# One score limit instead of a shift per row, values stored once, and a projection with eight buffers

**Profiler page.** The page is one execution under the profiler, slowest core; times in us unless marked ns, Lnnn a source line. Parts: engine busy times, 40 slices in busy tenths (PEclk is TensorE's granted clock), DMA queues, the critical chain, the costliest instruction groups (busy, mean ns, idle before and its releaser), DMA issues. The chain is left out here.

```text
span 10486.6 us, 532353 instructions
## 1 busy us (share of the span) xinstructions
PE 10080.8 (96%) x215026; PEld 5342.0 (51%) x215026; DVE 9417.9 (90%) x10074; ACT 10050.9 (96%) x7611; POOL 8162.7 (78%) x4159
## 2 busy tenths in 40 slices
PE   6699999999899999999989999999998999999998
PEld 3355555555455555555545555555554555555555
DVE  8699999999889999999989999999988999999997
ACT  6699999999899999999989999999998999999996
POOL 4488888888678888888858888888886888888884
PEclk9799999999999999999999999999999999999999
DMA  8311111111211111111121111111111111111113
GB/s 263 111 39 39 40 40 39 38 40 40 77 34 38 40 40 40 38 40 40 40 72 39 40 40 40 39 40 40 40 54 58 39 40 40 39 39 40 40 39 93
DMA packets 326850, 531.78 MB, mean 51 GB/s; under 512 B 40035, under 2 KB 282218, under 8 KB 319978
## 3 DMA queue, kind: packets, MB, share of 16 engines
q1 hardware_dynamic: 326762, 530.47, 15.2%
HBM read 437.44 MB, written 92.87 MB: 51 GB/s over the span
## 5 line engine op out<-in xcount | busy, mean ns | idle before, releaser
L842 POOL TENSOR_TENSOR arena<-arena 128x832 f32<-128x832 f32 x4096 | 8044.9, 1979 | 2051.6 <-ACT arena L822 1925.7
L765 DVE TENSOR_TENSOR arena<-scores,arena 128x832 f32<-128x832 f32 x9216 | 8817.5, 1019 | 838.4 <-PE scores L691 837.8
L816 ACT ACTIVATE arena<-arena 128x2496 f32<-128x2496 f32 (+2 forms) x3072 | 7279.1, 2369 | 0.0
L691 PE MATMUL scores<-queries,keys 75*32 75x512 bf16 (+1 forms) x106496 | 7042.6, 340 | 64.9 <-DVE arena L765 4.5
L712 PE MATMUL acc<-arena,values 128*9 128x208 f32 x106496 | 7004.1, 339 | 6.3 <-ACT arena L816 4.5
L691 PEld LDWEIGHTS scores<-queries,keys 75*32 75x32 bf16 x106496 | 2410.3, 95 | 2743.4 <-DVE arena L765 791.5
L822 ACT ACTIVATE arena<-scores 128x832 f32<-128x832 f32 x4096 | 3677.1, 942 | 24.7 <-PE scores L691 24.7
L712 PEld LDWEIGHTS acc<-arena,values 128*9 128x9 f32 x106496 | 2660.3, 90 | 1982.1 <-issue 54.3
L669 PE MATMUL scores<-ident,nat 128*128 128x128 f32 x384 | 61.1, 333 | 178.3 <-DVE nat L746 177.2
L233 POOL TENSOR_TENSOR arena<-nat,arena 128x1024 bf16<-128x1024 f32 x52 | 110.8, 2131 | 144.4 <-ACT arena L315 144.4
L755 DVE COPY attended_sb<-acc 105x208 f32<-105x208 f32 x512 | 187.0, 365 | 22.5 <-PE acc L712 22.5
(11 more groups left out here) (78 smaller groups left out, 727.7 us busy)
## 6 DMA issues: line engine op xcount, KB each, us to landing
keys<-qk_pieces SPq DMA_DIRECT2D x1536, 156.0 KB
queries<-qk_pieces SPq DMA_DIRECT2D x1536, 39.0 KB
values<-values SPq DMA_DIRECT2D x512, 117.0 KB, 4.9
qk_pieces<-arena SPq DMA_DIRECT2D x13, 3072.0 KB, 14.8
attended<-attended_sb SPq DMA_DIRECT2D x2048, 7.3 KB
values<-arena SPq DMA_DIRECT2D x26, 1152.0 KB, 7.1
nat<-in_adj SPq DMA_DIRECT2D x16, 1663.5 KB, 17.6
arena<-attended SPq DMA_DIRECT2D x26, 576.0 KB, 4.1
```

Of the source, the lines that this page charges most:

```text
L691: last = nc.tensor.matmul(scores[QR * c:QR * (c + 1), path.slot(t), a:a + w], keys[b][:, path.tile[t] * P + QR * c:path.tile[t] * P + QR * ...
L765: nc.vector.tensor_tensor(xd[:, path.buffer(b, t), :], scores[:, path.slot(t), 0:W], bias[:, path.tile[t], :], ALU.add).then_inc(biased, 1)
L816: nc.scalar.activation(e, e, ACT.Exp).then_inc(exped, 1)
L842: nc.gpsimd.tensor_tensor(e[:, :], e[:, :], bias[:, path.tile[t], :], ALU.mult).then_inc(factored, 1)
```

**Starting point.**

- median of three runs: 10489.29 us
- profiled execution, its own time: 10488.37 us
- profiled execution, span: 10486.6 us
- TensorE, ScalarE, VectorE, GpSimd busy, share of span: 96%, 96%, 90%, 78%
- last tile's last VectorE step in the preparation: 262.2 us
- load of the norms issued: 285.1 us
- last attended batch copied out: 10367.1 us
- first load of the projection issued: 10373.8 us

**Computes.**

```python
h = jnp.maximum(_layernorm(x, axis=-1), 0.0)        # x: 3327 x 128
q = (h @ Wq.T).reshape(d, n, 8)                     # d = 128 slices, n = 3327, 8 features
k = (h @ Wk.T).reshape(d, n, 8)
v = (h @ Wv.T).reshape(d, n, 8)
a = jnp.einsum('dnh,dmh->dnm', q, k) * d ** -0.5
a = jax.nn.softmax(a + adj + adj, axis=2)           # adj: 3327 x 3327
out = jnp.einsum('dnm,dmh->dnh', a, v).reshape(n, 8 * d)
return x + out @ Wo.T
```

**Patch.**

- One limit for all query rows takes the place of a shift per row. VectorE keeps the running maximum and minimum of every coordinate of the first bf16 pieces; after the last tile it takes the larger magnitude, squares it, sums over the 8 features, and takes the largest, for q and for k. The root of their product, times a factor for rounding, is the limit. It is written once into the spare rows of both query buffers. The norm store, the reload, the shift pieces and their load in each batch are gone. The choice of path compares the product of these bounds.
- The values are stored once; the shifted copy is made inside DRAM, two slices at a time, during the first part of the attention.
- The clip is a Relu in ScalarE's copy of the transposed tile, the square passes on ScalarE are gone, and the copy of the values moves from VectorE to ScalarE. The statistics use bn_stats and bn_aggr in two chunks, the first of four tiles. x and the weights load in another order. TensorE makes 14 transposes of the identity before the first weights arrive, and its loop over pairs is unrolled.
- The projection has eight buffers for heads, x and results, with x on semaphores of its own; Wo and the first three tiles of heads load during the last batches of the attention.

```diff
+ROUNDING = 1.02
+LIMIT = 220
+WARM = 14
...
+RINGS = 8
+EARLY_PAIRS = (3 * P * P) // (2 * N) + 1
...
+        early = Early(wo, nat[1][:, 0:H * P],
+                      [nat[0][:, 0:VC * P], nat[0][:, VC * P:2 * VC * P], nat[1][:, H * P:(H + VC) * P]],
+                      sem("wo_loaded"), [sem(f"heads_loaded{b}") for b in range(RINGS)])
+        attend(nc, sem, early, adj, qk_d, shift_d, v_d, o_d, bias, nat + nat_more, keys, queries, values, xd, xg, attended, ident,
                small, flag, scores, banks, flatp, acc)
...
+            load_x(0, EARLY // 2, x_loaded[0])
+            for m in range(3):
+                load_w(m)
+            load_x(EARLY // 2, PAIRS - 1, x_loaded[1])
...
-                sp.dma_start(norm_rows[bass.ds(pair * P, P), :],
-                             norm[b][:, 0, :, :].rearrange("p a g -> p (a g)")).then_inc(stored[b], 16)
                 sp.wait_ge(v_ready, pair * 2 + 2 + START)
                 sp.dma_start(v_d[P:2 * P, bass.ds(pair * (2 * P * VC), 2 * P * VC)], v_room[b]).then_inc(v_stored[b], 16)
-                sp.dma_start(v_d[0:P, bass.ds(pair * (2 * P * VC) + VC, 2 * P * VC)], v_room[b]).then_inc(v_stored[b], 16)
...
-            sp.dma_start(shift[:, :], qnorm_d[0:N * D].rearrange("(d n) -> d n", n=N)).then_inc(norms_loaded, 16)
-            for s, piece in enumerate((piece_a, piece_b, piece_c)):
-                sp.wait_ge(shift_piece, s + 1)
-                sp.dma_start(shift_d[s, 0:N * D].rearrange("(d n) -> d n", n=N), piece).then_inc(shift_stored, 16)
-            sp.dma_start(shift_d[:, N * D:FLAT], small[0:SPLIT, 384:384 + P // 2].bitcast(bf16)).then_inc(shift_stored, 16)
-            sp.wait_ge(shift_stored, 64)
...
+            for _ in range(WARM):
+                nc.tensor.transpose(banks[:, 5, 0:P], ident[:, :], ident[:, :])
...
-                nc.scalar.copy(h_t[a], acc[:, 0, 0:P]).then_inc(h_t_ready, 1)
+                nc.scalar.activation(h_t[a], acc[:, 0, 0:P], ACT.Relu).then_inc(h_t_ready, 1)
...
+                    act.wait_ge(ranged, i + 1)
                     for m in range(2):
                         src = flatp[:, 2 * m * BANK:2 * (m + 1) * BANK]
-                        scale = SCALE if m == 0 else 1.0
                         act.wait_ge(projected[m], i + 1)
                         nc.scalar.activation(pieces[b][:, 0, m, :, a, :], by_feature(src), ACT.Copy,
-                                             scale=scale).then_inc(first_piece[m], 1)
-                        act.wait_ge(normed[m], i + START)
-                        nc.scalar.activation(square[m], src, ACT.Square, scale=scale).then_inc(squared[m], 1)
+                                             scale=SCALE if m == 0 else 1.0).then_inc(first_piece[m], 1)
+                    act.wait_ge(projected[2], i + 1 + START)
+                    act.wait_ge(v_stored[b], before * 16 + START)
+                    nc.scalar.copy(v_out[b][:, :, a, 0:H],
+                                   flatp[:, 4 * BANK:6 * BANK].rearrange("p (h r) -> p r h", r=P)).then_inc(v_ready, 1)
...
-            link(nc.vector.reduce_sum(mean, x_all, axis=AX.X))
-            link(nc.vector.tensor_scalar(mean, mean, 1.0 / D, None, ALU.mult))
-            link(nc.vector.tensor_tensor(x_all, x_all, mean.unsqueeze(2).to_broadcast([P, NT, P]), ALU.subtract))
-            link(nc.vector.tensor_tensor(sq_all, x_all, x_all, ALU.mult))
-            link(nc.vector.reduce_sum(var, sq_all, axis=AX.X))
...
+                for t in range(first, last):
+                    ins = nc.vector.bn_stats(stats[:, t, :], x_all[:, t, :])
+                link(ins)
+                for t in range(first, last):
+                    ins = nc.vector.bn_aggr(moments[:, t, :], stats[:, t, :])
+                link(ins)
+                nc.vector.tensor_scalar(part(var), part(var), EPS, None, ALU.add).then_inc(var_ready, 1)
...
-                        nc.vector.reduce_sum(norm[b][:, m, a, :], square[m].rearrange("p (h g) -> p g h", g=P),
-                                             axis=AX.X).then_inc(normed[m], 1)
-                    dve.wait_ge(projected[2], i + 1 + START)
-                    dve.wait_ge(v_stored[b], before * 32 + START)
-                    nc.vector.tensor_copy(v_out[b][:, :, a, 0:H],
-                                          flatp[:, 4 * BANK:6 * BANK].rearrange("p (h r) -> p r h", r=P)).then_inc(v_ready, 1)
-                    dve.wait_ge(normed[1], i + 1 + START)
-                    nc.vector.tensor_tensor(top, top, norm[b][:, :, a, :], ALU.max).then_inc(norm_kept, 1)
-                    dve.wait_ge(norm_kept, i + 1)
-            for a in range(2):
-                clip(a, a)
+                    dve.wait_ge(ranged, i + 1)
+                    now = pieces[b][:, 0, :, :, a, :]
+                    for edge, op in ((high, ALU.max), (low, ALU.min)):
+                        last = nc.vector.tensor_tensor(edge[:, :, :, a, :], edge[:, :, :, a, :], now, op)
+                    last.then_inc(ranged, 1)
...
+            dve.wait_ge(ranged, NT + 2)
+            nc.vector.tensor_tensor(high[:, :, :, 0, :], high[:, :, :, 0, :], high[:, :, :, 1, :], ALU.max)
+            link(nc.vector.tensor_tensor(low[:, :, :, 0, :], low[:, :, :, 0, :], low[:, :, :, 1, :], ALU.min))
+            link(nc.vector.scalar_tensor_tensor(span, low[:, :, :, 0, :], -1.0, high[:, :, :, 0, :], ALU.mult, ALU.max))
+            for m in range(2):
+                dve.wait_ge(third_piece[m], NT + START)
+            link(nc.vector.tensor_tensor(size, span, span, ALU.mult))
+            link(nc.vector.reduce_sum(norms, size.rearrange("p m h g -> p m g h"), axis=AX.X))
+            nc.vector.tensor_reduce(peak, norms, AX.X, ALU.max).then_inc(peak_ready, 1)
             dve.wait_ge(peaks_ready, 1)
-            link(nc.vector.tensor_tensor(bound[:, 0:1], peaks[:, 0:1], peaks[:, 1:2], ALU.mult))
-            link(nc.vector.tensor_scalar(keep[:, 0:1], bound[:, 0:1], SAFE * SAFE, None, ALU.is_le))
-            nc.vector.tensor_copy(flag[:, :], keep[:, 0:1])
-            link(nc.vector.tensor_scalar(negkeep[:, 0:1], keep[:, 0:1], -1.0, None, ALU.mult))
-            dve.wait_ge(norms_loaded, 16)
-            nc.vector.tensor_scalar(shift[:, :], shift[:, :], peaks[:, 1:2], 1e-30, ALU.mult, ALU.max).then_inc(clamped, 1)
-            dve.wait_ge(shift_root, 1)
-            link(nc.vector.tensor_scalar(shift[:, :], shift[:, :], negkeep[:, 0:1], None, ALU.mult))
-            nc.vector.tensor_copy(piece_a, shift[:, :]).then_inc(shift_piece, 1)
-            dve.wait_ge(shift_piece, 1)
-            link(nc.vector.tensor_tensor(shift_rest[:, :], shift[:, :], piece_a, ALU.subtract))
-            nc.vector.tensor_copy(piece_b, shift_rest[:, :]).then_inc(shift_piece, 1)
-            dve.wait_ge(shift_piece, 2)
-            nc.vector.tensor_tensor(piece_c, shift_rest[:, :], piece_b, ALU.subtract).then_inc(shift_piece, 1)
+            link(nc.vector.tensor_tensor(bound, peaks[:, 0:1], peaks[:, 1:2], ALU.mult))
+            nc.vector.tensor_scalar(bound, bound, ROUNDING, None, ALU.mult).then_inc(bounded, 1)
+            dve.wait_ge(bounded, 1)
+            dve.wait_ge(limit_root, 1)
+            nc.vector.tensor_scalar(limit, ident[:, 0:1], keep, -1.0, ALU.mult, ALU.mult)
+            link(nc.vector.tensor_scalar(peak[:, 0:1], bound, SAFE * SAFE, None, ALU.is_le))
+            nc.vector.tensor_copy(flag[:, :], peak[:, 0:1])
...
+            for b in range(2):
+                nc.vector.tensor_copy(queries[b][0:SPLIT, :], small[0:SPLIT, LIMIT:LIMIT + 1].to_broadcast([SPLIT, W]))
...
+        def wrap(pair, n=2):
+            at = pair * (2 * NT * VC) + (2 - n) * NT * VC
+            sp.dma_start(v_d[0:P, bass.ds(at, n * NT * VC)],
+                         v_d[P:2 * P, bass.ds(at - VC, n * NT * VC)]).then_inc(wrapped, 16)
...
-            with sp.Fori(1, HALF) as pair:
+            with sp.Fori(1, HALF - 1) as pair:
+                wraps = sp.snap(pair * 16 + 16) if part == 0 else 0
                 for b in range(2):
-                    load(pair, b)
+                    load(pair, b, wraps)
+                    if part == 0 and b == 0:
+                        wrap(pair + 1)
                     store(pair - 1, b)
+            for b in range(2):
+                load(HALF - 1, b, HALF * 16)
+                store(HALF - 2, b)
             if part + 1 < PARTS:
                 load_adjacency(sp, part + 1, range(2))
+            else:
+                sp.wait_ge(turned, PARTS * RT * NG + START)
+                sp.dma_start(early.wo_raw, early.wo[:, :]).then_inc(early.wo_loaded, 16)
+                for b in range(2):
+                    sp.wait_ge(out_stored[b], 16 * CH * (HALF * (PARTS - 1) + EARLY_PAIRS) + START)
+                for n, buffer in enumerate(early.heads):
+                    sp.dma_start(buffer.rearrange("p (h g) -> p h g", g=P),
+                                 o_d.rearrange("h (r g) -> r h g", g=P)[n * P:(n + 1) * P]
```

(179 more changed lines are left out.)

149 lines of the change are left out of this document (64 added, 85 removed).

**Forecast.** Besides the long attention, DMA stores and VectorE were taken to bound the preparation, and the cost of a tile the projection. 10488 - 76 (preparation) - 25 (projection), attention unchanged, gave about 10387 us, range 10350 to 10425.

**Outcome.** Run time went down by 0.89%.

The changed kernel took 10395.85 us (median of 4 runs, 10394.2 to 10397.02), the kernel before 10489.87 us in the same comparison: 94.0 us less. The ratio is 0.9911, with a 95% interval of 0.9893 to 0.9928. The profiled execution took 10395.4 us and its span is 10393.5 us.

A forecast was written before the change was run, and what follows sets the result against it.

The forecast's parts named there:

- the first adj load of the attention: End of the preparation: forecast about 76 us earlier than 318.3 us, as 34 + 12 + 30.
- the projection: Last stage: a tile costs 3.0 us instead of 3.6 to 3.8, 18 us off; early loads save about 7; together 25 us.
- The attention: Long middle stage: TensorE busy 19.89 us of 20; one load fewer and value copies inside DRAM do not touch that; no change.
- The preparation: First residual to last tile: about 182 us instead of 216, 34 us off, with VectorE leading narrowly.
- VectorE, with 6.9 us of work a tile, 180 us in all, leads over stores of 166 us: Preparation: VectorE's work after the change would narrowly outlast the stores, 54.9 MB at 331 GB/s.
- the 2.2 us: Preparation: each bf16 maximum or minimum over 2048 elements on VectorE, scaled from 3.62 us for 3327 elements.
- The start: Before the preparation's tiles: early statistics let the first residual start near 33 us instead of 45.1, 12 us off.
- The end of the preparation: Last tile to first attention load: small reductions, one across partitions and a block change, about 27 us instead of 57.
- The way to the other side: Looser limit may pass 34, forcing the general path: about 80 us a batch, near 41000 us; called unlikely; slower overall 0.05.

**Why the prediction was right, and where its reasons were wrong.**

The forecast was 10387 us (10350 to 10425), and 10396 us was measured. The kernel is faster because its two short stages at the ends are: the first adj load of the attention comes 74.9 us earlier (318.3 to 243.4 us; forecast 76), and the projection is 25.2 us shorter (119.2 to 94.0 us; forecast 25). The attention lost 7.0 us of that (forecast 0).

The preparation, -28.4 us from the first residual to the last tile (forecast -34). The main cause is fewer bytes to store, 56.2 MB instead of 73.3 MB, in a stage that the stores pace. With the second store of the values put back (and the copies inside DRAM, which lie behind the stage, taken out) the stage took 213.6 us instead of 189.4 and the first adj load came 30.0 us later, while VectorE, with the same work, was less busy. The step that failed is that VectorE, with 6.9 us of work a tile, 180 us in all, leads over stores of 166 us. With the maxima and minima taken over 16 of 128 slices VectorE was busy 19.4 us of 50 instead of 39.7, the stage still took 179.4 us, and the first adj load came only 4.4 us sooner.

The stores lead because their 166 us were too low, for two reasons. The sum counted a KB of 1024 bytes as 1000: what it calls 54.9 MB is 56.2 MB in the profile's count, 170 us at 331 GB/s. And the stores have no single rate: the change removed the fast bytes (values, 430 GB/s) and kept the slow ones (pieces, 290 GB/s). Thirteen pairs of tiles at 3072 KB of pieces (10.85 us at 290 GB/s) and 1152 KB of values (2.74 us at 430 GB/s) are 177 us; the same sum with the values stored twice is 212 us, and 213.6 us was measured. Of the 12 us between 177 and 189 us, 10 went when the work of the maxima was cut. That cut also took GpSimd's subtraction from 2.71 to 2.16 us, and which of the two engines hands the stores their tiles late is not separated. The maxima themselves cost 1.84 us, not the 2.2 us that were taken from an operation with fp32 input.

The start, -13.9 us (forecast 12): five passes of 3.6 us over all of x gave way to statistics by tile. No run isolates it; the timelines show it.

The end of the preparation, -32.6 us (forecast -30). The chain of norm reload, root and shift pieces was the main part: left out of the kernel before, the first adj load came 27.7 us sooner and the kernel took 29.4 us less. What remains of the 32.6 us, about 5 us, would be the shorter drain of the last stores net of the new reductions; this rest is a difference of traces, and no run isolates it.

The attention, +7.0 us (forecast no change). The step that failed is that the value copies inside DRAM touch nothing; they delay the start. The first batch's loads now wait for the first copy, and were issued 19.5 us after the first adj load instead of 2.2 us; the next adj loads follow 30.5 us after it instead of 23.4. The first scores start 72.9 instead of 68.9 us after the first adj load, and the first part takes 2497.4 us instead of 2493.3. With the copies taken out again it took 2493.4 us and the first scores came after 67.1 us. In all traces the first part took 2495.2 to 2497.8 us with the copies (five kernels) and 2491.4 to 2493.4 us without them (three). So about 4 us are the copies. The other 3 us are spread over the other three parts, each of which differed by 3 to 5 us between kernels that are alike there, so they may be no effect of the change. The steady batches did not change: 51 periods took 972.1 us before and 972.5 us after.

The projection, -25.2 us (forecast 25, split 18 for eight buffers and 7 for early loads). The sum was right by luck, since its larger cause was wrong: the step that failed is that eight buffers give 18 us. With four buffers and all else of the change kept the projection took 89.3 us, less than with eight. The largest part is one wait: before, a load of heads waited until the tile that last used its buffer was added; now only until it is turned. That wait put back in the four-buffer kernel made it 106.8 us, 17.5 us more. The early loads are worth 7.6 us (101.6 us without them). Eight buffers cost 4.7 us, since the first x waits behind five loads of heads. These three add up to 20.4 us; the other 4.8 us, of which x on semaphores of its own may be a part, no run isolates. Nor was it run whether eight buffers would have hidden the old wait by themselves, as the prediction assumed; what is shown is that with the wait gone they are not needed.

The way to the other side, a looser limit that passes 34 and sends all engines down the general path, did not come: the trace after shows 9216 additions on VectorE and 4096 factors on GpSimd, the counts of the fast path (18 and 8 in each of 512 batches). No row shows the 80 us a batch at which the prediction priced that path.

**What to carry to other kernels.**

Where several kinds of stores share a stage, price each kind at the rate of its own stretch of the DMA view; the mean rate of the mix misleads as soon as a change removes one kind. Before adding buffers, list what must happen between the last use of a buffer and its next load: dropping a wait that the buffer does not need gave 17.5 us here, and with it gone four more buffers gave less than nothing. When work moves into the next stage's queue, look at what stands behind it at the start of that stage, where nothing is overlapped yet.

**What the runs showed of the hardware.**

VectorE's bf16 maximum of two 2048-element rows took 1.21 us undisturbed, and up to 3.16 us beside GpSimd's subtraction, whose own 2.13 us became 2.71 us in the mean. With VectorE's operation cut to 256 elements GpSimd's mean went back to 2.16 us. Timeline of the kernel after, first with VectorE's two maxima starting ahead of GpSimd, then the same two operations side by side:

```profile
33.44 2.36 DVE L391 TENSOR_TENSOR arena<-arena 128x2048 bf16<-128x2048 bf16 x2
...
34.60 5.29 POOL L232 TENSOR_TENSOR arena<-nat,arena 128x1024 bf16<-128x1024 f32 x2 [29.07 <-ACT arena L330]
...
38.86 5.18 DVE L391 TENSOR_TENSOR arena<-arena 128x2048 bf16<-128x2048 bf16 x2
...
40.13 5.90 POOL L232 TENSOR_TENSOR arena<-nat,arena 128x1024 bf16<-128x1024 f32 x2 [0.24 <-ACT arena L330]
```

VectorE's first pair took 2.36 us, and GpSimd's, which started during it, 5.29 us instead of twice 2.13; VectorE's second pair began while that one still ran and took 5.18 us. The Trainium skill, "SBUF — State Buffer", section "Who interferes with whom", says that a VectorE instruction with two SBUF inputs contends with a GpSimd instruction that reads SBUF. The same section of the Trainium skill calls the ports that the two share an exclusive lock. The traces fit one engine waiting until the other's instruction is through: the longest maximum, 3.16 us, is a little under its own 1.21 us and one GpSimd operation of 2.13 us together.

Stores of 512 B packets ran at 290 GB/s with all 16 DMA engines busy, stores of long rows at up to 430 GB/s. The Trainium skill, "DMA: Bandwidth & Descriptors", section "Specifications", gives 435 GB/s as the ceiling of the fabric, which the fast stretch nearly reaches; it also counts 512 B as enough for line rate, and here the measurement decides: 512 B packets came to two thirds of the fast rate. The two kinds of stores differ in the layout of their target in DRAM as well as in packet size, and no run separates these.
